# Squares summed over the channels: four identity matmuls on TensorE in three of four layers, in place of a reduction on VectorE

## The chip, the cores and the metric

One Trainium2 chip, one of its cores. The metric is the device time of one execution in microseconds (us), the median of several executions.

## The reference, cut to what matters

Four layers of the same family act on an image `x` of 128 x 128 positions with 32 channels. Each layer normalizes over the image, projects to two gated operands, multiplies them over one axis of the image for each channel, normalizes that product over the channels, projects it and adds the result to `x`:

```python
def _ln(x, g, b):
    mu = jnp.mean(x, axis=-1, keepdims=True)
    var = jnp.mean(jnp.square(x - mu), axis=-1, keepdims=True)
    return (x - mu) * jax.lax.rsqrt(var + EPS) * g + b
...
AT = jnp.einsum('bqrc,bkrc->bqkc', Q, K)
AT = _ln(AT, g_out, b_out)
return (AT @ wv1 + bv1) * V
...
x = x + _L0_conv_ref(_gn(x), ...)
```

The second, third and fourth layer differ in where the output gate is applied and in what is normalized, not in the product (`einsum`) and in the variance over its 32 channels, which is what this change is about.

## The kernel before, in words

The kernel is one hand-written program for each engine (PE = TensorE, DVE = VectorE, ACT = ScalarE, POOL = GpSimd, SP = SyncE for transfers); each runs its own list in the written order, and semaphores tie them together. No planner orders the work. All data stay in the core's own memory between the load of `x` and the store.

Each layer has a stage of eight chunks (group norm, centring, projection, gating), which fills `operands`, then the product stage, then a tail of eight chunks (normalize, turn back, project, gate, add to `x`).

In the product stage PE makes 32 products of 128 x 128, one for each channel, in eight banks of four channels (L1062). ACT copies each bank to `product` (L459) and squares it to `sq2` (L466). POOL adds up the squares of banks 0, 1, 2, 4 and 5 elementwise (`POOL_SQUARES`, L349): its four additions leave `sq2_sum`, 128 rows, 128 positions `i` and the four channels `c` of a bank side by side, c innermost. DVE sums over channels: `sums` (L792) the product of banks 0 to 5, `squares` (L796) the squares of banks 3, 6 and 7, and L813 what POOL left. PE adds the product of the last two banks itself, eight matmuls into `sum_ps` (L1069). So mean and variance of each position come together on DVE:

```python
n_pool = mark(vector.tensor_reduce(part[:, 1, 1], sq2_sum[:, ...], AX.X, ALU.add))   # L813
...
n_mean = mark(vector.scalar_tensor_tensor(now, total, -1.0 / C ** 2, total, ALU.mult, ALU.mult))
squares(7, part[:, 1, 2])
vector.wait_ge(dve, n_mean)
n_both = mark(vector.scalar_tensor_tensor(now, total_sq, 1.0 / C, now, ALU.mult, ALU.add))
```

L817 and L819 add the totals (helper line L799), L824 makes `n_mean`, L827 `n_both`, L832 adds the squares of bank 7 in two halves (`last_step`), L836 clips, and then follow the steps of the inverse root (L537 to L551, or L562 to L577 in the layers with `ROOT_IN_PSUM`) and the normalizing multiplications `norm_product` (L862).

PE meanwhile runs, right behind L1069, the last five output gates (`project_gate`, L1034, five gates of two passes each); in the first layer the twelve small matmuls of `output_weights` (L938, L941) stand before them. ACT turns these into gates (L415). Then PE waits for the first normalized chunks and turns them back (`normed_back`, L1106), ACT copies or scales them (L492; in the third layer L488), and PE projects (L1115; third layer L1122). In the second layer the gate is made from the product, so no gates stand behind L1069.

In the third layer (`GATE_FIRST`) DVE also writes the mean (L822) as soon as the total is there, and POOL subtracts it from `product` (L363). POOL adds the results to `x` (L372) in every layer, one chunk after the other.

Of the kernel before, what the change touches and what calls it, by code (L numbers as in the profile page):

```python
# [33 lines left out]
ALU = mybir.AluOpType  # L34
ACT = mybir.ActivationFunctionType
AX = mybir.AxisListType

P = 128
N = 128
C = 32  # L40
# [10 lines left out]
CB = C // NB  # L51
LAYERS = 4
SQ = 4
POOL_SQUARES = (0, 1, 2, 4, 5)
PE_SUMS = 2
POOL_NORMS = (3, 0, 0, 3)
EARLY_GATES = 3

# [21 lines left out]
def build(nc, x_d, mask_d, const_d, w_in_d, w_out_d, vec_d, bias_d, out_d):  # L80
    with ExitStack() as ctx:
        def sb(name, shape, dt=F32):
            return ctx.enter_context(nc.sbuf_tensor(name, shape, dt))

        def sem(name):
            return ctx.enter_context(nc.semaphore(name))
# [9 lines left out]
        ident, average, own_bd, centre = (const[:, P * n:P * (n + 1)] for n in range(4))  # L96
# [33 lines left out]
        part = sb("part", [P, 2, 4, N])  # L130
        sums2 = sb("sums2", [P, 2, 2, N])
        var2 = sb("var2", [P, N])
# [23 lines left out]
        sq2_sum = sig[:].rearrange("p h b o -> p h (b o)").rearrange("p h (i c) -> p h i c", c=CB)  # L156


        ps = ctx.enter_context(nc.psum_tensor("ps", [P, 8, CH], F32))
# [5 lines left out]
        last_ps = ps[:, 6:8]  # L165
        shift_ps = ps[:, 0, P * GATE_FIRST.index(True):]
        sum_ps = ps[:, 1, N:2 * N]
        raw_ps = ps[:, 6]

        s_const, s_w_in, s_w_out = sem("s_const"), sem("s_w_in"), sem("s_w_out")  # L170
# [9 lines left out]
        dve = sem("dve")  # L180
# [22 lines left out]
        s_prod_sum = sem("s_prod_sum")  # L203
        s_prodsb = sem("s_prodsb")
        s_part_sq = sem("s_part_sq")
        s_sq2 = sem("s_sq2")
        s_w_g = sem("s_w_g")
        s_w_bias = sem("s_w_bias")
# [28 lines left out]
        def parts_bank(l):  # L237

            bank = ps[:, 0 if GATE_FROM_PRODUCT[l] else 3]
            return [bank[:, N * n:N * (n + 1)] for n in (1, 2, 3, 0)]  # L240
# [50 lines left out]
        def _(pool):  # L291
# [34 lines left out]
            for l in range(LAYERS):  # L326
# [23 lines left out]

                for t in range(T - POOL_NORMS[l], T):
                    if t == T - POOL_NORMS[l]:
                        pool.wait_ge(s_rs2_pool, sum(n > 0 for n in POOL_NORMS[:l + 1]))
                    i = slice(IC * t, IC * (t + 1))
# [167 lines left out]
        def _(vector):  # L522
            done = [0]

            def mark(ins):
                done[0] += 1
                ins.then_inc(dve, 1)
                return done[0]
# [4 lines left out]
            def root_step(n, v, w, to, ready=None):  # L533

                guess, square, term, step = w
                if n == 0:
                    ins = vector.tensor_scalar(guess.bitcast(I32), v.bitcast(I32), -0.5, GUESS, ALU.mult, ALU.add)  # L537
                elif n == 1:
                    ins = vector.tensor_tensor(square, guess, guess, ALU.mult)
                elif n == 2:  # L540
                    ins = vector.tensor_tensor(term, square, v, ALU.mult)
                elif n == 3:
                    ins = vector.scalar_tensor_tensor(step, term, -STEP_A, guess, ALU.add, ALU.mult)
                elif n == 4:
                    ins = vector.tensor_tensor(square, step, step, ALU.mult)
                elif n == 5:
                    ins = vector.scalar_tensor_tensor(term, square, STEP_B ** 2, v, ALU.mult, ALU.mult)
                elif n == 6:
                    ins = vector.scalar_tensor_tensor(guess, term, -10.0 / 3.0, term, ALU.add, ALU.mult)
                else:  # L550
                    ins = vector.scalar_tensor_tensor(to, guess, 5.0, step, ALU.add, ALU.mult)  # L551
                if ready is not None:
                    ins.then_inc(ready, 1)
                else:
                    return mark(ins)
# [52 lines left out]
            for l in range(LAYERS):  # L608
# [36 lines left out]
                last_step = {}  # L645
# [142 lines left out]
                in_psum = parts_bank(l)  # L788

                def sums(first, end, to):  # L790
                    vector.wait_ge(s_prodsb, 2 * (NB * l + end) - 1)
                    return mark(vector.tensor_reduce(to, product[:, :, CB * first:CB * end], AX.X, ALU.add))  # L792

                def squares(b, to):
                    vector.wait_ge(s_prodsb, 2 * (NB * l + b + 1))
                    vector.tensor_reduce(to, sq2[:, b % SQ], AX.X, ALU.add).then_inc(s_part_sq, 1)  # L796

                def add(to, one, other):
                    return mark(vector.tensor_tensor(to, one, other, ALU.add))  # L799
# [5 lines left out]
                add(in_psum[1], part[:, 0, 0], in_psum[0])  # L805
                n = sums(4, NB - PE_SUMS, part[:, 0, 1])
                squares(6, part[:, 1, 0])
# [1 line left out]
                n_sum = add(sums2[:, 0, 1], part[:, 0, 1], in_psum[1])  # L809
                vector.wait_ge(s_part_sq, 3 * l + 2)  # L810
                n_sq = add(in_psum[2], part[:, 1, 0], in_psum[2])
                vector.wait_ge(s_sq2, (len(POOL_SQUARES) - 1) * (l + 1))
                n_pool = mark(vector.tensor_reduce(part[:, 1, 1], sq2_sum[:, len(POOL_SQUARES) % 2], AX.X, ALU.add))  # L813
                vector.wait_ge(dve, n_sum)
                vector.wait_ge(s_prod_sum, l + 1)
                total, total_sq = (sums2[:, n, 0] for n in range(2))
                n_total = add(total, sums2[:, 0, 1], sum_ps)  # L817
                vector.wait_ge(dve, n_pool)
                n_sq = add(total_sq, part[:, 1, 1], in_psum[2])  # L819
                vector.wait_ge(dve, n_total)  # L820
                if GATE_FIRST[l]:
                    vector.tensor_scalar(mean[:], total, 1.0 / C, None, ALU.mult).then_inc(s_mean, 1)  # L822
                now = in_psum[3] if ROOT_IN_PSUM[l] else var2[:]
                n_mean = mark(vector.scalar_tensor_tensor(now, total, -1.0 / C ** 2, total, ALU.mult, ALU.mult))  # L824
                squares(7, part[:, 1, 2])
                vector.wait_ge(dve, n_mean)
                n_both = mark(vector.scalar_tensor_tensor(now, total_sq, 1.0 / C, now, ALU.mult, ALU.add))  # L827

                halves = slice(0, N // 2), slice(N // 2, N)
                vector.wait_ge(s_part_sq, 3 * (l + 1))  # L830
                vector.wait_ge(dve, n_both)
                last_step = [mark(vector.scalar_tensor_tensor(now[:, i], part[:, 1, 2, i], 1.0 / C, now[:, i], ALU.mult,  # L832
                                                              ALU.add)) for i in halves]
                for h, i in enumerate(halves):
                    vector.wait_ge(dve, last_step[h])
# [7 lines left out]
                for n in range(0 if ROOT_IN_PSUM[l] else ROOT_STEPS):  # L843
                    for h, i in enumerate(halves):
                        vector.wait_ge(dve, last_step[h])
                        steps = [root2[:, k, i] for k in range(4)]
                        if n < ROOT_STEPS - 1:
                            last_step[h] = root_step(n, var2[:, i], steps, None)
                            continue
                        if h == 1 and POOL_NORMS[l]:  # L850
                            root_step(n, var2[:, i], steps, rs2[:, i], s_rs2_pool)
# [4 lines left out]
                def norm_product(t):  # L856
                    if t in (0, T // 2):
                        vector.wait_ge(s_rs2, 2 * l + 1 + t // (T // 2))
                    if GATE_FIRST[l]:
                        vector.wait_ge(s_centred, t + 1)  # L860
                    i = slice(IC * t, IC * (t + 1))
                    vector.tensor_tensor(z2[:, i], product[:, i], rs2_of_dve[:, i].unsqueeze(2).broadcast_to([P, IC, C]),  # L862
                                         ALU.mult).then_inc(s_z2, 1)
# [12 lines left out]
                for t in range(T):  # L876
# [6 lines left out]
                    else:  # L883
                        vector.wait_ge(s_out, outs(l) + t + 1)
                        if GATE_FROM_PRODUCT[l]:
# [3 lines left out]
                            else:  # L889
                                vector.wait_ge(s_xp_last, 1)  # L890
                        vector.scalar_tensor_tensor(chunk(y, t), out_ps[:, t % 2], out_shift[:, l:l + 1], chunk(gateT, t),  # L891
                                                    ALU.add, ALU.mult).then_inc(s_y, 1)
                    if t + at_once < T - POOL_NORMS[l]:
                        norm_product(t + at_once)
# [16 lines left out]
        def _(pe):  # L911
# [34 lines left out]
            for l in range(LAYERS):  # L946
# [110 lines left out]
                for b in range(NB):  # L1057
                    if b >= 4:
                        pe.wait_ge(s_prodsb, 2 * (NB * l + b - 3))
                    for c in range(CB):  # L1060
                        ch = CB * b + c
                        last = pe.matmul(in_ps[:, b % 4, N * c:N * (c + 1)], operands[:, C + ch], operands[:, ch],  # L1062
                                         start=True, stop=True)
                    last.then_inc(s_prod, 1)


                first = CB * (NB - PE_SUMS)
                for ch in range(first, C):
                    last = pe.matmul(sum_ps, operands[:, C + ch], operands[:, ch], start=ch == first, stop=ch == C - 1)  # L1069
                last.then_inc(s_prod_sum, 1)  # L1070


                if l == 0:
                    output_weights()
# [19 lines left out]
                def normed_back(t):  # L1094
                    by_dve = T - POOL_NORMS[l]
                    if t < by_dve:
                        pe.wait_ge(s_z2, T * l - sum(POOL_NORMS[:l]) + t + 1)
                    else:
                        pe.wait_ge(s_z2_pool, sum(POOL_NORMS[:l]) + t - by_dve + 1)
                    if GATE_FIRST[l] and t >= 4:  # L1100
                        pe.wait_ge(s_u, t - 3)
                    elif not GATE_FIRST[l] and t >= 2:
                        pe.wait_ge(s_z2T, T * l + t - 1)
                    for b in range(BL):
                        i0 = IC * t + G * b
                        last = pe.transpose(normed_bank(l, t)[:, N * b:N * (b + 1)], z2[:, i0:i0 + G], ident)  # L1106
                    last.then_inc(s_z2ps, 1)
# [85 lines left out]
```

## Time and profile before

| | |
|---|---|
| median of 3 executions | 300.19 us (299.85 to 300.22) |
| the profiled execution: its own time | 299.54 us |
| its span, first to last instruction | 297.7 us |
| PE busy (matmul) | 269.7 us, 91% |
| DVE busy | 242.1 us, 81% |
| ACT busy | 180.8 us, 61% |
| POOL busy | 139.7 us, 47% |
| granted clock of TensorE | full in all 40 slices |

Times in the rows below count from the start of the span. A row of the timeline is: start (us), length (us), engine, line, operation, out<-in, how many; in brackets how long the engine had been idle before it and who ended that. Lengths of matmuls overlap, as they are pipelined; the distance between two starts is what one costs. A matmul of f32 counts as two instructions (two passes), a transpose as one.

### The profile page before, as it was taken

To read this page: it belongs to the slowest core of one execution; us is meant where nothing else is said; L and a number is where in the kernel's file an instruction comes from. 1 tells how busy PE (TensorE), PEld (TensorE's weight loads), DVE (VectorE), ACT (ScalarE), POOL (GpSimd) and SP (SyncE) were. 2 spreads that over 40 slices of the span, in tenths; PEclk is the share of its full clock that TensorE was granted. 3 is DMA by queue.
4 is the path that set the end of the run, shared out by engine and by line. 5 is a ranking of instruction groups with operands and counts; after the bars stand their busy time and mean duration, and the time that the engine had idled before them with its cause. 6 is when DMAs were issued, how large, how long until landed. Compare 5 with 4: busy or idle time off the path is not lost.

```text
span 297.7 us, 4882 instructions
## 1 busy us (share of the span) xinstructions
PE 269.7 (91%) x1630; PEld 186.8 (63%) x1630; DVE 242.1 (81%) x744; ACT 180.8 (61%) x317; POOL 139.7 (47%) x125
## 2 busy tenths in 40 slices
PE   4999889999988997799999899899799899899894
PEld 2576676785555786684654678659354477669451
DVE  4589997698969997588687899857998799945964
ACT  1078656775336875487631697559592678669541
POOL 0114877437900569277590047836885000005385
PEclk9999999999999999999999999999999999999999
DMA  7500000000000000000000000000000000000015
GB/s 231 203 1 2 0 2 1 2 0 1 0 2 0 0 4 0 3 0 0 0 2 0 1 2 0 2 0 2 1 1 0 0 3 0 2 0 2 0 71 211
DMA packets 3049, 5.62 MB, mean 19 GB/s; under 512 B 465, under 2 KB 593, under 8 KB 3026
## 3 DMA queue, kind: packets, MB, share of 16 engines
q1 hardware_dynamic: 3026, 5.33, 5.0%
q8 instruction: 13, 0.21, 0.3%
q14 instruction: 10, 0.08, 0.1%
HBM read 3.23 MB, written 2.10 MB: 18 GB/s over the span
## 4 chain that ended last, share of the span: by engine, by line
PE 43%; DVE 41%; ACT 9%; issue 4%; DMA 1%; DVEq 0%
PE ps L1004 9%; DVE operands L691 7%; PE ps L1062 6%; PE ps L1115 6%; DVE rs L649 5%; DVE zp L684 4%; PE ps L915 4%; PE ps L976 3%; PE ps L1034 3%; PE ps L988 3%; ACT product L459 2%; DVE bn L871 2%; PE ps L1092 2%; ACT sq L466 2%; PE ps L1106 2%
## 5 line engine op out<-in xcount | busy, mean ns | idle before, releaser
L341 POOL TENSOR_TENSOR operands<-operands,mask 128x512 f32<-128x512 f32 x42 | 53.5, 1287 | 56.2 <-DVE operands L691 38.4
L1004 PE MATMUL ps<-w_operand,zT 64*128 64x256 f32 x512 | 66.1, 391 | 1.6 <-DVE operands L691 0.6
L1004 PEld LDWEIGHTS ps<-w_operand,zT 64*128 64x128 f32 x512 | 48.6, 186 | 12.7 <-issue 9.7
L691 DVE TENSOR_TENSOR operands<-ps,sig 128x512 f32<-128x512 f32 x64 | 42.9, 685 | 8.9 <-ACT sig L410 8.6
L410 ACT ACTIVATE sig<-ps 128x512 f32<-128x512 f32 x64 | 38.1, 596 | 19.3 <-PE ps L1004 19.2
L386 ACT ACTIVATE xg<-xT,gbias,gscale 128x512 f32<-128x512 f32 (+1 forms) x32 | 24.6, 780 | 35.2 <-DVE gbias L637 35.2
L372 POOL TENSOR_TENSOR xT<-xT,operands 128x512 f32<-128x512 f32 x28 | 35.8, 1285 | 3.9 <-DVE operands L891 2.6
L976 PE MATMUL ps<-const,xg 128*128 128x128 f32 x256 | 35.6, 285 | 2.1 <-ACT xg L386 1.1
L976 PEld LDWEIGHTS ps<-const,xg 128*128 128x128 f32 x256 | 30.7, 191 | 10.9 <-issue 4.3
L915 PE MATMUL ps<-xT 128*128 128x512 f32 x60 | 30.3, 641 | 4.0 <-DMA xT<-in_x 4.0
L1062 PEld LDWEIGHTS ps<-operands 128*128 128x128 f32 x256 | 29.0, 192 | 5.7 <-issue 5.2
L1062 PE MATMUL ps<-operands 128*128 128x128 f32 x256 | 29.5, 276 | 2.8 <-DVE operands L732 2.8
L349 POOL TENSOR_TENSOR sig<-sq 128x512 f32<-128x512 f32 x4 | 5.1, 1272 | 55.4 <-ACT sq L466 55.4
L403 ACT ACTIVATE zT<-ps,inv_c 128x512 f32<-128x512 f32 x32 | 21.9, 685 | 10.6 <-PE ps L988 10.5
L988 PE MATMUL ps<-const,zp 128*128 128x128 f32 x128 | 21.0, 285 | 7.6 <-DVE zp L684 5.2
L1106 PEld LDWEIGHTS ps<-const,operands 128*128 128x128 f32 x128 | 15.3, 141 | 18.3 <-issue 15.9
L891 DVE SCALAR_TENSOR_TENSOR operands<-ps,out_shift,gateT 128x512 f32<-128x512 f32 x24 | 18.0, 749 | 10.1 <-PE ps L1115 5.5
L1115 PE MATMUL ps<-zp,w_out 128*128 128x512 f32 x48 | 24.6, 605 | 0.7 <-ACT zp L492 0.7
L459 ACT ACTIVATE product<-ps 128x512 f32<-128x512 f32 x32 | 21.6, 674 | 5.8 <-PE ps L1062 5.8
L988 PEld LDWEIGHTS ps<-const,zp 128*128 128x128 f32 x128 | 13.5, 141 | 16.7 <-DVE zp L684 9.8
L492 ACT ACTIVATE zp<-ps 128x512 f32<-128x512 f32 x24 | 14.1, 597 | 15.0 <-PE ps L1106 15.0
L1034 PE MATMUL ps<-zT,w_gate 128*128 128x512 f32 x48 | 22.8, 608 | 0.0
(127 smaller groups left out, 458.0 us busy)
## 6 DMA issues: line engine op xcount, KB each, us to landing
xT<-in_x SPq DMA_DIRECT2D x8, 256.0 KB, 4.2
out<-xT SPq DMA_DIRECT2D x8, 256.0 KB, 2.0
w_in_raw<-in_w_in SPq DMA_DIRECT2D x1, 320.0 KB, 5.4
w_out_raw<-in_w_out SPq DMA_DIRECT2D x1, 320.0 KB, 5.8
const<-in_const SPq DMA_DIRECT2D x1, 259.0 KB
mask<-in_mask SPq DMA_DIRECT2D x1, 192.0 KB, 5.5
vec<-in_vec SPq DMA_DIRECT2D x1, 10.5 KB
bias_row<-in_bias SPq DMA_DIRECT2D x1, 2.5 KB
```

What stands on the lines that cost most here:

```text
L341: pool.tensor_tensor(half, half, m, ALU.mult).then_inc(s_masked, 1)
L372: pool.tensor_tensor(chunk(xT, t), chunk(xT, t), chunk(y, t), ALU.add).then_inc(s_xnew, 1)
L410: act.activation(sig[:, h].rearrange("p b (o k) -> p b o k", k=G), half_of(h, 1), ACT.Sigmoid).then_inc(s_sig, 1)
L459: act.activation(product[:, :, CB * b:CB * (b + 1)], bank.rearrange("p c i -> p i c"), ACT.Copy).then_inc(s_prodsb, 1)
L691: vector.tensor_tensor(to, half_of(h, 0), sig[:, h].rearrange("p b (o g) -> p b o g", g=G), ALU.mult).then_inc(s_op, 1)
L915: pe.matmul(bank, xT[:, 0:P], chunk(xT, 0), start=True, stop=True)
L976: last = pe.matmul(to, xg[:, p % 2, s], centre, start=True, stop=True)
L988: last = pe.transpose(zt_ps[:, N * b:N * (b + 1)], zp[:, p % 2, G * b:G * (b + 1)], ident)
L1004: last = pe.matmul(to, z, w_operand[own, l], start=True, stop=True)
L1034: pe.matmul(gate_bank(t), weights, chunk(zT, t), start=True, stop=True).then_inc(s_gate_ps, 1)
L1062: last = pe.matmul(in_ps[:, b % 4, N * c:N * (c + 1)], operands[:, C + ch], operands[:, ch], start=True, stop=True)
L1115: pe.matmul(out_ps[:, t % 2], w_out[:, l].rearrange("p g c -> p (g c)"), z2T[:, t % 2], start=True, stop=True).then_inc(s_out, 1)
```

## The change

In the first, third and fourth layer PE sums what POOL accumulated: four matmuls with the identity as the stationary operand, one for each channel `c` of the bank, accumulated into `sq_ps` (columns 0 to 127 of bank 5). They stand behind the eight matmuls of `sum_ps` and ahead of `output_weights` and the gates, and wait for POOL's last addition. DVE's L813 falls away in these layers; the reduction of bank 7 (`squares(7)`) moves up into its place, and `last_step` takes `sq_ps` in place of bank 7's sum. The intermediate variance lies in `var2` in these layers. The second layer keeps its order.

```diff
+PE_SQUARES = (True, False, True, True)
...
+        sq_ps = ps[:, 5, 0:N]
...
-                vector.wait_ge(s_sq2, (len(POOL_SQUARES) - 1) * (l + 1))
-                n_pool = mark(vector.tensor_reduce(part[:, 1, 1], sq2_sum[:, len(POOL_SQUARES) % 2], AX.X, ALU.add))
+                if PE_SQUARES[l]:
+                    squares(7, part[:, 1, 2])
+                    rest = part[:, 1, 2]
+                else:
+                    vector.wait_ge(s_sq2, (len(POOL_SQUARES) - 1) * (l + 1))
+                    rest = part[:, 1, 1]
+                    n_sq = mark(vector.tensor_reduce(rest, sq2_sum[:, len(POOL_SQUARES) % 2], AX.X, ALU.add))
...
-                vector.wait_ge(dve, n_pool)
-                n_sq = add(total_sq, part[:, 1, 1], in_psum[2])
+                vector.wait_ge(dve, n_sq)
+                if PE_SQUARES[l]:
+                    vector.wait_ge(s_part_sq, 3 * (l + 1))
+                n_sq = add(total_sq, rest, in_psum[2])
...
-                n_mean = mark(vector.scalar_tensor_tensor(now, total, -1.0 / C ** 2, total, ALU.mult, ALU.mult))
-                squares(7, part[:, 1, 2])
+                far = var2[:] if PE_SQUARES[l] else now
+                n_mean = mark(vector.scalar_tensor_tensor(far, total, -1.0 / C ** 2, total, ALU.mult, ALU.mult))
+                if not PE_SQUARES[l]:
+                    squares(7, part[:, 1, 2])
                 vector.wait_ge(dve, n_mean)
-                n_both = mark(vector.scalar_tensor_tensor(now, total_sq, 1.0 / C, now, ALU.mult, ALU.add))
+                n_both = mark(vector.scalar_tensor_tensor(far, total_sq, 1.0 / C, far, ALU.mult, ALU.add))
...
-                vector.wait_ge(s_part_sq, 3 * (l + 1))
+                if PE_SQUARES[l]:
+                    vector.wait_ge(s_pe_sq, sum(PE_SQUARES[:l + 1]))
+                    rest = sq_ps
+                else:
+                    vector.wait_ge(s_part_sq, 3 * (l + 1))
+                    rest = part[:, 1, 2]
...
+                if PE_SQUARES[l]:
+
+                    pe.wait_ge(s_sq2, (len(POOL_SQUARES) - 1) * (l + 1))
+                    for c in range(CB):
+                        last = pe.matmul(sq_ps, ident, sq2_sum[:, len(POOL_SQUARES) % 2, :, c], start=c == 0, stop=c == CB - 1)
+                    last.then_inc(s_pe_sq, 1)
```

## Rows read from the trace of the kernel before

**Rows 1.** The profile page: busy time of the engines, and the chain that ended last.

```profile
PE 269.7 (91%) x1630; PEld 186.8 (63%) x1630; DVE 242.1 (81%) x744; ACT 180.8 (61%) x317; POOL 139.7 (47%) x125
PE 43%; DVE 41%; ACT 9%; issue 4%; DMA 1%; DVEq 0%
```

**Rows 2.** Timeline of DVE, end of the fourth layer's product stage.

```profile
276.44 0.68 DVE L813 TENSOR_REDUCE part<-sig 128x128 f32<-128x512 f32 x1
...
277.43 0.28 DVE L824 SCALAR_TENSOR_TENSOR var<-sums 128x128 f32<-128x128 f32 x1
277.63 0.68 DVE L796 TENSOR_REDUCE part<-sq 128x128 f32<-128x512 f32 x1
278.23 0.28 DVE L827 SCALAR_TENSOR_TENSOR var<-sums,var 128x128 f32<-128x128 f32 x1
278.61 0.36 DVE L832 SCALAR_TENSOR_TENSOR var<-part,var 128x64 f32<-128x64 f32 x2
...
281.38 3.07 DVE L862 TENSOR_TENSOR operands<-product,ps 128x512 f32<-128x512 f32 x5
```

**Rows 3.** Timeline of PE, first layer, from the product's sums to the first projection.

```profile
61.11 1.95 PE L1069 MATMUL ps<-operands 128*128 128x128 f32 x16
62.90 0.83 PE L938 MATMUL ps<-w_scaled,const 128*128 128x128 f32 x6
...
64.42 4.56 PE L1034 MATMUL ps<-zT,w_gate 128*128 128x512 f32 x10
68.82 1.16 PE L1106 MATMUL ps<-const,operands 128*128 128x128 f32 x8
70.15 1.12 PE L1115 MATMUL ps<-zp,w_out 128*128 128x512 f32 x2 [0.17 <-ACT zp L492]
```

**Rows 4.** Timeline of DVE, first layer: the first normalizing multiplications.

```profile
67.99 3.07 DVE L862 TENSOR_TENSOR operands<-product,ps 128x512 f32<-128x512 f32 x5
```

**Rows 5.** Lines by form, DVE: busy time, mean ns of one, idle before.

```profile
L862 DVE TENSOR_TENSOR operands<-product,ps 128x512 f32<-128x512 f32 x26 | 16.4, 680 | 0.0
```

**Rows 6.** Timeline of PE, third and fourth layer: gates, then the first normalized chunks.

```profile
207.95 4.46 PE L1034 MATMUL ps<-zT,w_gate 128*128 128x512 f32 x10
214.16 2.36 PE L1106 MATMUL ps<-const,operands 128*128 128x128 f32 x16 [1.76 <-DVE operands L862]
...
276.28 4.46 PE L1034 MATMUL ps<-zT,w_gate 128*128 128x512 f32 x10
282.20 1.16 PE L1106 MATMUL ps<-const,operands 128*128 128x128 f32 x8 [1.46 <-DVE operands L862]
```

**Rows 7.** Timeline of ACT, third and fourth layer: last square, last gate, first copy.

```profile
212.44 0.60 ACT L415 ACTIVATE gateT<-ps 128x512 f32<-128x512 f32 x1 [0.26 <-PE ps L1034]
214.83 2.75 ACT L488 ACTIVATE ps<-ps,vec,g_root 128x512 f32<-128x512 f32 x4 [1.79 <-PE ps L1106]
...
275.61 0.78 ACT L466 ACTIVATE sq<-ps 128x512 f32<-128x512 f32 x1
...
280.78 0.60 ACT L415 ACTIVATE gateT<-ps 128x512 f32<-128x512 f32 x1 [0.26 <-PE ps L1034]
282.87 1.13 ACT L492 ACTIVATE zp<-ps 128x512 f32<-128x512 f32 x2 [1.49 <-PE ps L1106]
```

**Rows 8.** Timeline of DVE: an instruction that waits for the one before it.

```profile
85.32 0.16 DVE L620 TENSOR_SCALAR gvar<-ps 128x1 f32<-128x1 f32 x1 [0.41 <-PE ps L954]
85.52 0.15 DVE L623 TENSOR_SCALAR groot<-gvar 128x1 int32<-128x1 int32 x1
```

**Rows 9.** Timeline of POOL: last additions of squares (layers 1, 3, 4); third layer's sums.

```profile
60.14 2.70 POOL L349 TENSOR_TENSOR sig<-sig,sq 128x512 f32<-128x512 f32 x2 [0.25 <-ACT sq L466]
...
205.19 2.69 POOL L349 TENSOR_TENSOR sig<-sig,sq 128x512 f32<-128x512 f32 x2 [0.25 <-ACT sq L466]
...
218.30 8.92 POOL L372 TENSOR_TENSOR xT<-xT,operands 128x512 f32<-128x512 f32 x7 [0.83 <-ACT operands L496]
...
273.52 2.69 POOL L349 TENSOR_TENSOR sig<-sig,sq 128x512 f32<-128x512 f32 x2 [0.25 <-ACT sq L466]
```

More of the change, by code:

```diff
@@ L205, in build @@
         s_part_sq = sem("s_part_sq")
+        s_pe_sq = sem("s_pe_sq")
         s_sq2 = sem("s_sq2")
@@ L823, in _ @@
                 now = in_psum[3] if ROOT_IN_PSUM[l] else var2[:]
-                n_mean = mark(vector.scalar_tensor_tensor(now, total, -1.0 / C ** 2, total, ALU.mult, ALU.mult))
-                squares(7, part[:, 1, 2])
+                far = var2[:] if PE_SQUARES[l] else now
+                n_mean = mark(vector.scalar_tensor_tensor(far, total, -1.0 / C ** 2, total, ALU.mult, ALU.mult))
+                if not PE_SQUARES[l]:
+                    squares(7, part[:, 1, 2])
                 vector.wait_ge(dve, n_mean)
-                n_both = mark(vector.scalar_tensor_tensor(now, total_sq, 1.0 / C, now, ALU.mult, ALU.add))
+                n_both = mark(vector.scalar_tensor_tensor(far, total_sq, 1.0 / C, far, ALU.mult, ALU.add))
                 halves = slice(0, N // 2), slice(N // 2, N)
-                vector.wait_ge(s_part_sq, 3 * (l + 1))
+                if PE_SQUARES[l]:
[4 more added lines that the diff above has]
+                    rest = part[:, 1, 2]
                 vector.wait_ge(dve, n_both)
-                last_step = [mark(vector.scalar_tensor_tensor(now[:, i], part[:, 1, 2, i], 1.0 / C, now[:, i], ALU.mult,
+                last_step = [mark(vector.scalar_tensor_tensor(now[:, i], rest[:, i], 1.0 / C, far[:, i], ALU.mult,
                                                               ALU.add)) for i in halves]
```

## The prediction

> **What bounds the kernel now.** I began with the page's engine totals: no engine is full, and the chain that ended last is shared almost evenly by PE (43%) and DVE (41%) [rows 1]. So a microsecond of DVE counts only where DVE stands on the chain, and a microsecond given to PE is paid where PE stands on it. The change acts at one place, behind the product of three layers, so I then read the timelines of the five engines there, layer by layer.
>
> In the fourth layer DVE is the bound. It goes without a pause from L813 at 276.44 to L832 at 278.61 and through the inverse root to the first normalizing multiplication at 281.38 [rows 2], which takes 0.68 [rows 5] and ends at 282.06; PE starts L1106 at 282.20 after 1.46 us of idling for it [rows 6]. So DVE to PE takes 0.14. The third layer is the same, with 1.76 us of idling [rows 6]; the DVE pattern of rows 2 stands there too. Both layers have PE time to give, and are short of DVE time.
>
> In the first layer it is the other way round. Behind L1069, PE has the twelve matmuls of the output weights and then the gates, and runs without an idle entry from 61.11 to L1106 at 68.82 [rows 3]. DVE's first normalized chunk ends at 67.99 + 0.68 = 68.67 [rows 4, 5], visible to PE at 68.81: a tie, with PE full all the way. Time saved on DVE alone buys nothing here, and time added to PE is paid in full.
>
> **What the change costs and saves.** *On PE it adds* four f32 matmuls of 128 columns, eight passes, in three layers. A pass of that size costs (62.90 - 61.11) / 16 = 0.112 in the sums of the product [rows 3]; eight cost 0.90. They wait for POOL's last addition, which ends at 60.14 + 2.70 = 62.84 in the first layer, at 207.88 in the third and at 276.21 in the fourth [rows 9], while PE would have gone on at 62.90, 207.95 and 276.28 [rows 3, 6]. What POOL needs to wake PE no row shows: between nothing and, by the nearest case, the 0.14 of DVE. I take 0.14, as it is the one wake of PE by another engine's data that I measured here. The squares then start 0.07 to 0.08 late, and everything behind them on PE by D = 0.98 (lower end 0.90). Queued behind that wait are the output weights and the gates, and behind these ACT's gates (L415).
>
> One point of the price is open. These matmuls read every fourth word of what POOL left, while all matmuls of the trace read neighbouring words. The lower bound is the 0.112 of a unit step. The upper bound is the gate's pass, which runs over 512 words, the same stretch that a strided pass covers: (68.82 - 64.42) / 10 = 0.44 [rows 3]. I take 0.112, since both move 128 columns, and keep the rest for a rival. Here the Trainium skill speaks against the change: "Advanced Engine Details and Errata", section SBUF Cachelines, says that accesses which each fall in another 16-byte line are penalized, as two hits on a line are needed for full speed, and a step of four f32 words is just that. No row here shows such a read on PE; by the rule, read as half speed, the sum would be 302.5, by the row of the unit step 300.2.
>
> *On DVE it removes* a reduction. Before, L813 to L832 takes 278.61 - 276.44 = 2.17 [rows 2]. Now `squares(7)` stands in L813's place. It has the same size, and its input is there: ACT's last square ends at 275.61 + 0.78 = 276.39 [rows 7], 0.05 ahead of the 276.44 [rows 2]. So the stretch to L824 stays 0.99. But `squares(7)` had stood between `n_mean` and `n_both` and hidden that the second needs the first. They now follow directly: 0.28 for the first and a gap, which is 85.52 - 85.48 = 0.04 for a single wait [rows 8], so 0.32 instead of the 0.20 from 277.43 to 277.63. From `n_both` to L832 it stays 0.38, a gap of 0.10 for two waits [rows 2]. New sum 0.99 + 0.32 + 0.38 = 1.69, gain 0.48. With the gap of 0.10 it would be 0.42, with none 0.52; I take the single wait, because `n_both` has one.
>
> The new wait of L832 for PE costs nothing: `sq_ps` is ready at 276.35 + 0.90 + 0.16 (the last pass outlives its slot by 1.95 - 16 x 0.112, rows 3) = 277.41, and L832 comes at 278.13. The cover is 0.72; it would be gone if a pass cost 0.20. That L832 reads one operand from PSUM I cost at nothing, at worst the gap of 0.10 seen between dependent instructions. The buffer of POOL's sums is written next by the gating of the following layer, and bank 5 only in the tail, so neither holds anyone up. In the third layer the mean leaves DVE when it did before, and POOL, free 0.83 ahead of its next stage [rows 9], stays ahead when that comes 0.48 earlier. No transfer moves.
>
> **Layer by layer.** *Third:* L1106 could start at 214.16 - 0.48 = 213.68. PE is through with the gates at 207.95 + 4.40 (ten passes) + 0.97 = 213.32, ACT at 212.44 + 0.60 + 0.97 = 214.01 against the 214.83 - 0.48 = 214.35 of its next step [rows 6, 7]. Both in time: -0.48. *Fourth:* wanted 281.72 and 282.39; PE is through at 276.28 + 4.40 + 0.97 = 281.65 and ACT at 280.78 + 0.60 + 0.97 = 282.35 [rows 6, 7]. Just in time, with 0.07 and 0.04 to spare: -0.48. *First:* the 0.98 stand wholly on PE's path; L1106 moves to 69.80, ACT's copies and the projection (L1115, which waited for ACT [rows 3]) move as well: +0.98. The 0.48 of DVE are lost there, as PE is then late by more. *Second:* unchanged.
>
> Sum: 0.98 - 0.48 - 0.48 = +0.02, so 299.54 becomes 299.56. That profiled execution is 0.65 under the median of 300.19; carried over, I predict **300.2**. About 0.2% (0.6 us) is what a measurement of this kernel can tell from no change.
>
> **Rivals.** *A, slower: the step in memory halves the rate of the passes.* For it: each column comes from a place of its own, which no matmul here does. Against: at the granted 2.4 GHz 128 columns would be through in 0.053 at one per cycle, and a pass takes 0.112 [rows 3], so between two reads there may be time to spare. At 0.224 a pass D is 1.87. First layer +1.87. Third: ACT's gates end at 213.04 + 1.86 = 214.90 against 214.83, so +0.07 in place of -0.48. Fourth: 281.38 + 1.86 = 283.24 against 282.87, +0.37. Sum +2.3: 302.5. It decides from about 0.15 a pass (D = 1.29: the first layer pays 1.29, the fourth gains only 0.20, the third 0.48, together +0.6). At 0.44 a pass the same working gives +7.5, 307.7. The rule of the skill named above is this case.
>
> *B, faster: the first layer does not pay.* If PE had slack that the modelled ends of matmuls hide, the block is absorbed, and as DVE ties there the 0.48 might count a third time: between -0.96 and -1.44, 299.2 to 298.7. Against it: ten gate passes at an even 0.44 and no idle entry [rows 3].
>
> *C, no gain: the wait takes the reduction's place.* `squares(7)` is ready with 0.05 to spare. If ACT came 0.3 later, each gain would shrink to 0.18, and the sum is +0.6: 300.8. Nothing that the change does delays ACT before that square.
>
> **How the numbers follow.** The forecast gets 0.68. A gets 0.14: no row shows such a read, but a pass has that time to spare. B 0.12, C 0.06. The forecast's own range, with D from 0.90 to 0.98, gains of 0.42 to 0.52 and the scatter of the three executions, is 299.7 to 300.6. The range reaches to B's end and to C, and leaves out A and its surroundings: 298.7 to 300.9. Faster by over 0.2%: B's larger part and a little of the forecast, 0.12. Slower: A and a part of C, 0.17. Within: 0.71.
>
> **What would show it.** Right: in the third and fourth layer L813 is gone, L832 starts about 0.48 earlier against the last square, and L1106 follows DVE as before; in the first layer L1106 starts 0.98 later against L1069, without a pause of PE; eight passes spaced 0.112. Wrong: passes spaced wider (A); L1106 of the first layer less than 0.9 late (B); a gap ahead of `squares(7)` (C); or a gap ahead of L832, which would mean that PE's sum comes late; or L1106 of the fourth layer starting behind the gates and not behind DVE, as its margin is only 0.07.

## The result and the profile after

The changed kernel takes 302.07 us (median of 9) against 299.96 us for the kernel before (median of 9): ratio 1.0073, 95% interval 1.0057 to 1.0090. It is slower by 2.1 us; 300.2 was forecast, with a range up to 300.9. What happened is rival A, 302.5, in the first and fourth layer, and in the third a cost that the prediction had nowhere.

PE in the first layer, timeline (the line numbers have moved: L1086 is the old L1069, L1093 the new matmuls, L955 the old L938, L1051 the old L1034, L1129 the old L1106). It answers to [rows 3]:

```profile
61.13 1.95 PE L1086 MATMUL ps<-operands 128*128 128x128 f32 x16
62.92 2.07 PE L1093 MATMUL ps<-sig,const 128*128 128x128 f32 x8
64.81 0.85 PE L955 MATMUL ps<-w_scaled,const 128*128 128x128 f32 x6
65.58 0.82 PE L958 MATMUL ps<-vec,w_out_raw 32*128 32x1 f32 x6
66.34 4.56 PE L1051 MATMUL ps<-zT,w_gate 128*128 128x512 f32 x10
70.73 1.04 PE L1129 MATMUL ps<-const,operands 128*128 128x128 f32 x8
```

From the first new matmul to whatever follows it, 64.81 - 62.92 = 1.89 us pass for the eight passes. In the trace each pass starts 0.23 after the one before; only the first takes longer, 0.29, as it still waits for POOL. (The 0.236 of the expectations below is 1.89 / 8, with that wait in it.) The eight matmuls in the line above are of the same size and take 0.112 a pass. PE has no pause, so everything behind is late by that block, up to the turn of the normalized chunks.

The new line in all three layers (first line weight loads, second line matmuls; min/median/max of one in ns, first and last start in us), and who waited for it:

```profile
L1093 PEld LDWEIGHTS ps<-sig,const x24: 186/208/209, 62.9 to 279.9; 128*128 128x128 f32 x24
L1093 PE MATMUL ps<-sig,const x24: 406/407/465, 62.9 to 280.1; 128*128 128x128 f32 x24
...
  DVE var L849: 0.7, 2
```

The profile gives such a pass a length of 407 ns, and 275 ns to a pass of the product. DVE now waits for PE twice, 0.35 each, ahead of L849 (the old L832); about 0.10 of that is the gap which stands there without a wait too.

DVE in the third layer, timeline, with the start of POOL's subtraction (L366). It answers to [rows 2]:

```profile
210.02 0.68 DVE L799 TENSOR_REDUCE part<-sq 128x128 f32<-128x512 f32 x1
...
211.14 0.28 DVE L835 SCALAR_TENSOR_TENSOR var<-sums 128x128 f32<-128x128 f32 x1
211.30 2.10 POOL L366 TENSOR_TENSOR product<-product,mean 128x512 f32<-128x512 f32 x2 [1.51 <-DVE mean L832]
211.46 1.04 DVE L839 SCALAR_TENSOR_TENSOR var<-sums,var 128x128 f32<-128x128 f32 x1
212.60 0.36 DVE L849 SCALAR_TENSOR_TENSOR ps<-ps,var 128x64 f32<-128x64 f32 x2
...
215.53 2.47 DVE L879 TENSOR_TENSOR operands<-product,ps 128x512 f32<-128x512 f32 x4
```

`squares(7)` stands in L813's place and L835 and L839 follow at the forecast distance of 0.32. But L839, `n_both`, takes 1.04 us. In the first and fourth layer the same instruction takes 0.29 (fourth layer):

```profile
279.61 0.29 DVE L835 SCALAR_TENSOR_TENSOR var<-sums 128x128 f32<-128x128 f32 x1
279.93 0.29 DVE L839 SCALAR_TENSOR_TENSOR var<-sums,var 128x128 f32<-128x128 f32 x1
280.57 0.36 DVE L849 SCALAR_TENSOR_TENSOR var<-ps,var 128x64 f32<-128x64 f32 x2 [0.35 <-PE ps L1093]
```

There POOL is idle; in the third layer it has begun to subtract the mean 0.16 earlier. PE of the third and fourth layer and ACT of the fourth, to be held against [rows 6, 7]:

```profile
211.75 4.47 PE L1051 MATMUL ps<-zT,w_gate 128*128 128x512 f32 x10
216.36 2.36 PE L1129 MATMUL ps<-const,operands 128*128 128x128 f32 x16
...
280.36 4.47 PE L1051 MATMUL ps<-zT,w_gate 128*128 128x512 f32 x10
284.67 1.04 PE L1129 MATMUL ps<-const,operands 128*128 128x128 f32 x8
...
284.87 0.60 ACT L418 ACTIVATE gateT<-ps 128x512 f32<-128x512 f32 x1 [0.26 <-PE ps L1051]
285.36 1.08 ACT L495 ACTIVATE zp<-ps 128x512 f32<-128x512 f32 x2
```

In the fourth layer the idle time of [rows 6] is gone: L1129 starts behind the gates, not behind DVE, and ACT goes from its last gate straight to the copy, as in rival A. In the third layer PE still waits for DVE: the first normalized chunk ends at 215.53 + 0.68 = 216.21, and L1129 starts 0.15 later.

To divide the loss among the layers I take, in each trace, the stretch from ACT's first copy of the product (L459, after L462) to the first normalization of the next layer (L386, after L389), in the fourth layer to the start of DVE's last addition to `x` (L905, after L922). For the first layer after:

```profile
55.08 0.60 ACT L462 ACTIVATE product<-ps 128x512 f32<-128x512 f32 x1 [1.17 <-PE ps L1079]
...
88.80 1.31 ACT L389 ACTIVATE xg<-xT,gbias,gscale 128x256 f32<-128x256 f32 x2 [8.04 <-DVE gbias L640]
```

and before:

```profile
55.06 0.60 ACT L459 ACTIVATE product<-ps 128x512 f32<-128x512 f32 x1 [1.19 <-PE ps L1062]
...
86.87 1.30 ACT L386 ACTIVATE xg<-xT,gbias,gscale 128x256 f32<-128x256 f32 x2 [8.04 <-DVE gbias L637]
```

33.72 - 31.81 = +1.91. The fourth layer ends before and after with

```profile
294.27 0.90 DVE L905 TENSOR_TENSOR xT<-xT,operands 128x512 f32<-128x512 f32 x1
...
296.76 0.91 DVE L922 TENSOR_TENSOR xT<-xT,operands 128x512 f32<-128x512 f32 x1
```

and begins at 268.44 and 270.63: 26.13 - 25.83 = +0.30. All layers, and the runs of the next section:

| against the stretch before (us) | first (31.81) | third (32.18) | fourth (25.83) |
|---|---|---|---|
| forecast | +0.98 | -0.48 | -0.48 |
| rival A | +1.87 | +0.07 | +0.37 |
| the change | +1.91 | +0.27 | +0.30 |
| e1 unit reads | +0.99 | +0.28 | -0.48 |
| e2 unit reads, mean in PSUM | +0.99 | -0.47 | -0.48 |
| e4 channel outermost everywhere, PE in the third and fourth | +1.06 | +0.26 | +0.27 |
| e5 banks in rows, not the first layer | 0.00 | -0.48 | -0.48 |
| e6 banks in rows, all three | +0.98 | -0.48 | -0.49 |

The change's three layers add up to 2.48; the two profiled executions, 302.04 and 299.54, differ by 2.50, the medians by 2.1.

### The profile page after: what moved, and what is told of

It is laid out like the page before. It is cut to its first block, busy times and chain, and to the rows that moved or that the text cites. A ratio compares the mean times of both kernels' runs of the same rounds, so it can differ in the third digit from the quotient of the medians.

```text
span 300.2 us, 4930 instructions
## 1 busy us (share of the span) xinstructions
PE 275.2 (92%) x1654; PEld 192.2 (64%) x1654; DVE 241.2 (80%) x741; ACT 180.7 (60%) x317; POOL 139.8 (47%) x125
## 4 chain that ended last, share of the span: by engine, by line
PE 48%; DVE 39%; ACT 7%; issue 4%; DMA 1%; DVEq 0%
PE ps L1021 9%; PE ps L1079 8%; DVE operands L694 7%; PE ps L1138 5%; DVE rs L652 5%; PE ps L1051 5%; DVE zp L687 4%; PE ps L932 4%; PE ps L993 3%; PE ps L1005 3%; DVE bn L888 2%; PE ps L1115 2%; DVE operands L908 2%; PE ps L1129 2%; PE ps L1086 2%
## 5 line engine op out<-in xcount | busy, mean ns | idle before, releaser
L389 ACT ACTIVATE xg<-xT,gbias,gscale 128x512 f32<-128x512 f32 (+1 forms) x32 | 24.6, 780 | 35.2 <-DVE gbias L640 35.2
L462 ACT ACTIVATE product<-ps 128x512 f32<-128x512 f32 x32 | 21.6, 675 | 5.7 <-PE ps L1079 5.7
L1129 PEld LDWEIGHTS ps<-const,operands 128*128 128x128 f32 x128 | 15.5, 141 | 14.6 <-issue 12.6
L1051 PE MATMUL ps<-zT,w_gate 128*128 128x512 f32 x48 | 22.8, 608 | 0.0
```

What stands on the lines that cost most here:

```text
L389: act.activation(xg[:, p % 2, first:], chunk(xT, p)[:, first:], ACT.Identity, bias=gbias[:], scale=gscale[:]).then_inc(s_xg, 1)
L1051: pe.matmul(gate_bank(t), weights, chunk(zT, t), start=True, stop=True).then_inc(s_gate_ps, 1)
```

## The experiments

Theory S: the step in memory sets the price of a pass. Theory L: `n_both` of the third layer stood behind POOL because both its operands lie in SBUF. Their rivals stand in the expectations.

**e1, unit reads.** The sums are of other positions than the reference's.

```diff
-  last = pe.matmul(sq_ps, ident, sq2_sum[:, len(POOL_SQUARES) % 2, :, c], ...)
+  last = pe.matmul(sq_ps, ident, sq2_sum[:, len(POOL_SQUARES) % 2, N // CB * c:N // CB * (c + 1)].rearrange("p i c -> p (i c)"), ...)
```

> The four matmuls read 128 neighbouring words each (the first quarter of the positions with all their channels, and so on) in place of every fourth word, so the squares that PE adds are those of other positions; number and size of the matmuls stay. Theory S (the step in memory sets the price of a pass): a pass falls from 0.236 us to 0.112, the first layer pays 0.98 in place of 1.93, the fourth gains 0.48, the third pays about 0.28, because n_both there took 1.04 us in place of 0.28 beside POOL; sum +0.8 us, ratio 1.0026. Rival T (something else about these matmuls makes them dear, the accumulation into one bank or the identity as stationary operand): passes stay at 0.236 and the ratio at 1.007.

Ratio 1.0027 (1.0012 to 1.0042). Third layer of this run, PE:

```profile
209.27 1.15 PE L1093 MATMUL ps<-sig,const 128*128 128x128 f32 x8
210.25 2.31 PE L1051 MATMUL ps<-zT,w_gate 128*128 128x512 f32 x5
```

The block takes 0.98 in place of 1.89, with the same count, size, stationary operand and bank. S holds, T falls. The first and the fourth layer come to the forecast, with +0.99 and -0.48; the third stays at +0.28 although PE is now early enough and idles for DVE, with L839 still at 1.04:

```profile
210.86 1.04 DVE L839 SCALAR_TENSOR_TENSOR var<-sums,var 128x128 f32<-128x128 f32 x1
...
215.76 2.36 PE L1130 MATMUL ps<-const,operands 128*128 128x128 f32 x16 [1.05 <-DVE operands L879]
```

**e2, the same with the mean in PSUM.**

```diff
-  n_mean = mark(vector.scalar_tensor_tensor(far, total, -1.0 / C ** 2, total, ALU.mult, ALU.mult))
+  n_mean = mark(vector.scalar_tensor_tensor(now, total, -1.0 / C ** 2, total, ALU.mult, ALU.mult))
...
-  n_both = mark(vector.scalar_tensor_tensor(far, total_sq, 1.0 / C, far, ALU.mult, ALU.add))
+  n_both = mark(vector.scalar_tensor_tensor(far, total_sq, 1.0 / C, now, ALU.mult, ALU.add))
```

> As the run before (squares of other positions), and n_mean goes to PSUM in the third layer, so that n_both there has one operand in SBUF and one in PSUM in place of two in SBUF. Theory L (DVE with two SBUF operands stood behind POOL's subtraction): L839 of the third layer falls from 1.04 us to 0.28 and the third layer gains 0.48; with the other two layers 0.98 - 0.48 - 0.48 = +0.02 us, ratio 1.000. Rival (the 1.04 us come from somewhere else, for instance from PE writing bank 5): L839 stays near 1.04 and the ratio stays that of the run before, 1.0026.

Ratio 1.0008 (0.9991 to 1.0024). Third layer, DVE:

```profile
210.80 0.29 DVE L835 SCALAR_TENSOR_TENSOR ps<-sums 128x128 f32<-128x128 f32 x1
211.12 0.29 DVE L839 SCALAR_TENSOR_TENSOR var<-sums,ps 128x128 f32<-128x128 f32 x1
```

1.04 became 0.29, and the third layer went from +0.28 to -0.47. PE's matmuls into bank 5 are the same as in e1, so that rival falls, and L holds: only the place of the intermediate, written by L835 and read by L839, differs.

**e3, other steps.** The sums are of other words than the reference's.

```diff
+  step = (2, 1, 3, 8)[l]
+  flat = sig[:].rearrange("p h b o -> p (h b o)")
-  last = pe.matmul(sq_ps, ident, sq2_sum[:, len(POOL_SQUARES) % 2, :, c], ...)
+  last = pe.matmul(sq_ps, ident, flat[:, c:c + step * (N - 1) + 1:step], ...)
```

> The four matmuls read with step 2 in the first layer, 3 in the third and 8 in the fourth, other words than the sums need. Theory S1 (a price for each column that comes from a place of its own, none where two neighbours share one): 0.112 a pass at step 2, 0.236 at step 8, between the two or 0.236 at step 3. Rival S2 (the price grows with the stretch that is swept): 0.15 to 0.17 at step 2, about 0.2 at step 3, 0.44 or more at step 8.

This kernel ran once (301.76 us), and only the lengths of the blocks are read from it. The three layers in order, each block with the line that follows it on PE:

```profile
63.48 1.18 PE L1095 MATMUL ps<-sig,const 128*128 128x128 f32 x8
64.50 0.83 PE L955 MATMUL ps<-w_scaled,const 128*128 128x128 f32 x6
...
209.54 1.63 PE L1095 MATMUL ps<-sig,const 128*128 128x128 f32 x8
211.00 1.46 PE L1051 MATMUL ps<-zT,w_gate 128*128 128x512 f32 x3
...
278.15 2.10 PE L1095 MATMUL ps<-sig,const 128*128 128x128 f32 x8
280.07 1.47 PE L1051 MATMUL ps<-zT,w_gate 128*128 128x512 f32 x3
```

| step, words | 1 (e1) | 2 | 3 | 4 (the change) | 8 |
|---|---|---|---|---|---|
| block of eight passes, us | 0.98 | 1.02 | 1.46 | 1.89 | 1.92 |
| from pass to pass behind the first, us | 0.11 | 0.11 to 0.12 | 0.17 | 0.23 | 0.23 |

With two reads in each group of four words a pass costs next to nothing more than at a unit step, with one about double, and from there the step does not matter: S1. Step three fits too: there four reads fall into three groups, and if each group costs as much as two reads at a unit step, a pass costs 6/4 of the unit price; measured is 0.17 / 0.112 = 1.5. S2 with its 0.44 a pass falls, and with it the upper bound of the prediction.

**e4, the channel outermost everywhere.** The third and fourth layer alone sum on PE.

```diff
-PE_SQUARES = (True, False, True, True)
+PE_SQUARES = (False, False, True, True)
-        sq2 = sb("sq2", [P, SQ, N, CB])
+        sq2 = sb("sq2", [P, SQ, CB, N])
...
-                vector.tensor_reduce(to, sq2[:, b % SQ], AX.X, ALU.add)
+                vector.tensor_reduce(to, sq2[:, b % SQ].rearrange("p c i -> p i c"), AX.X, ALU.add)
```

(ACT's square, `sq2_sum`, L813 and the matmul follow the new order; `n_mean` as in e2.)

> The whole computation. The squares are kept with the channel outermost, so that PE reads neighbouring words and DVE reduces with a step of 128 words; n_mean in PSUM in the third layer; only the third and fourth layer sum on PE. By my theory the passes cost 0.112 and both layers gain 0.48: -0.96 us, ratio 0.9968, if DVE reduces at a step as fast as before (0.68 us for 128x512). If DVE pays for the step as PE does, squares(3), (6) and (7) take about 1.3 us each and every layer loses 0.6 or more: ratio 1.005 or higher.

Ratio 1.0067 (1.0044 to 1.0090): slower. DVE's reductions of squares:

```profile
L799 DVE TENSOR_REDUCE part<-sq x8: 1027/1054/1070, 62.2 to 279.0; 128x128 f32<-128x512 f32 x8
```

1.05 in place of 0.68, not the 1.3 I had put there, but on the path in every layer: against before the first pays 1.06, the second 0.81, the third 0.26 and the fourth 0.27. PE's block of the third and fourth layer takes 0.98, as in e1. The step had only been moved from one engine to another.

**e5, rows only where PE reads them.** Of the five banks that POOL adds, and only in layers that sum on PE, the squares lie with the channel outermost; banks 3, 6 and 7 keep DVE's order. `n_mean` as in e2, and the first layer keeps its reduction on DVE.

```diff
-PE_SQUARES = (True, False, True, True)
+PE_SQUARES = (False, False, True, True)
+        sq2_rows = sq2[:].rearrange("p r i c -> p r (i c)").rearrange("p r (c i) -> p r c i", c=CB)
+        sum_rows = sig[:].rearrange("p h b o -> p h (b o)").rearrange("p h (c i) -> p h c i", c=CB)
...
+                    rows = PE_SQUARES[l] and b in POOL_SQUARES
-                    act.activation(sq2[:, b % SQ], bank.rearrange("p c i -> p i c"), ACT.Square)
+                    act.activation(sq2_rows[:, b % SQ] if rows else sq2[:, b % SQ],
+                                   bank if rows else bank.rearrange("p c i -> p i c"), ACT.Square)
...
-  last = pe.matmul(sq_ps, ident, sq2_sum[:, len(POOL_SQUARES) % 2, :, c], ...)
+  last = pe.matmul(sq_ps, ident, sum_rows[:, len(POOL_SQUARES) % 2, c], ...)
```

> The whole computation. Only the banks that POOL adds, and only in layers that sum on PE, are squared with the channel outermost, so that PE reads neighbouring words and DVE keeps its unit step; n_mean in PSUM in the third layer; the third and fourth layer alone sum on PE. If step, two operands in SBUF and the full PE of the first layer were all that was wrong: passes at 0.112 to 0.123, DVE's reductions at 0.68, both layers gain 0.48, -0.96 us in all, ratio 0.9968. Rival: the fourth layer's margin of 0.04 to 0.07 is used up by passes of 0.123 (0.09 more in all) and its gain is 0.4 or less, ratio 0.997 to 0.998.

Ratio 0.9965 (0.9950 to 0.9980), 298.93 us against 300.01 for the kernel before: faster. Both layers gain their 0.48. Fourth layer, PE and DVE:

```profile
275.52 1.15 PE L1097 MATMUL ps<-sig,const 128*128 128x128 f32 x8
276.51 4.46 PE L1055 MATMUL ps<-zT,w_gate 128*128 128x512 f32 x10
280.96 1.17 PE L1133 MATMUL ps<-const,operands 128*128 128x128 f32 x8
```

```profile
275.68 0.68 DVE L803 TENSOR_REDUCE part<-sq 128x128 f32<-128x512 f32 x1
...
277.38 0.36 DVE L853 SCALAR_TENSOR_TENSOR var<-ps,var 128x64 f32<-128x64 f32 x2
...
280.13 3.07 DVE L883 TENSOR_TENSOR operands<-product,ps 128x512 f32<-128x512 f32 x5
```

From the reduction to L853 it is 277.38 - 275.68 = 1.70; the prediction had worked out 1.69. DVE's first chunk ends at 280.13 + 0.68 = 280.81, and PE starts L1133 0.15 later, so it still waits for DVE. Its ten gate passes would have let it go on sooner: in the fourth layer of the change, where nothing else holds PE, L1129 comes 284.67 - 280.36 = 4.31 after the first of them, here 280.96 - 276.51 = 4.45. The margin is about 0.14, not the 0.07 of the prediction, and the rival (gain 0.4 or less) falls.

**e6, the same with the first layer.**

```diff
-PE_SQUARES = (False, False, True, True)
+PE_SQUARES = (True, False, True, True)
```

> As the run before, but with the first layer on PE too, as in the change. If the first layer is bound by PE, it pays 0.98 to 1.07 against the run before: +0.0 to +0.1 us against the kernel before, ratio 1.000. Rival B of the prediction (the first layer has slack on PE, or the 0.48 of DVE count there): the ratio falls to that of the run before or lower, 0.997 to 0.995.

Ratio 1.0015 (0.9997 to 1.0033), no change that the runs can tell, and the first layer pays 0.98 against before, although DVE's first normalization there comes 0.48 earlier in the stretch. Rival B falls: the first layer is bound by PE.

**e7, the change in the first layer alone.**

```diff
-PE_SQUARES = (True, False, True, True)
+PE_SQUARES = (True, False, False, False)
```

> The change as it is (step of four words), in the first layer alone. If the layers add up as their traces say, it pays 1.93 of the change's 2.5 us: ratio 1.0064. If the loss came mainly from the third and fourth layer, it is under 1.003.

Ratio 1.0062 (1.0038 to 1.0087), as the +1.91 of the table says. PE's block takes 1.89 here too:

```profile
63.41 2.07 PE L1093 MATMUL ps<-sig,const 128*128 128x128 f32 x8
65.30 0.85 PE L955 MATMUL ps<-w_scaled,const 128*128 128x128 f32 x6
```

(Only the first layer of this profile is read: from 218.0 to 221.4 us, in the third layer, the granted clock was 0.50, the lower of its two levels; in the six us before, PE was busy for 4.25.)

## Why the prediction was wrong

**The step that failed** is the price of a pass: "I take 0.112, since both move 128 columns". It is 0.23, the block 1.89 in place of 0.98, and e1 and e3 show that the step of four words alone makes it so. The two bounds, 0.112 and 0.44, held the truth, and the reason for the lower one was weak: equal columns say nothing of how they are fetched. Rival A had the mechanism, its place in the first and fourth layer and nearly its price (0.224), with a chance of 0.14 that was too small, as the one reason against it came from no row with such a read. Its total, 302.5 against 302.07, is in part luck: in the third layer the loss has another cause, below. The reason against it, that between two reads there may be time to spare, is true for a step of two and no further. The rule of the Trainium skill weighed there ("Advanced Engine Details and Errata", section SBUF Cachelines) is borne out by these runs: full speed with two hits in a line, about half with one (0.98 us for the block at step one, 1.89 at step four).

**A step that was missing**: the change keeps the intermediate variance in `var2` in all three layers. In the third this is a move out of PSUM, and I did not cost it. It gives `n_both` two operands in SBUF just when POOL reads SBUF as well, 1.04 us in place of 0.29 (e2). These 0.75 less the gain of 0.48 are the third layer's +0.27: DVE sets the pace there, in the change as in e1 (+0.28). For such an instruction the Trainium skill states a rule: by "SBUF — State Buffer", section Who interferes with whom, a DVE instruction with two SBUF inputs takes its second through a port that it shares with GpSimd, and the one that starts later waits for the other. The traces agree: L839 starts 0.16 after POOL's L366, of which two take 2.10, so the first ends near 212.35, and L839 ends at 212.50. POOL's second subtraction is held up in turn: it takes 1.10 us here and 1.05 in e2. Had the mean stayed in PSUM, PE and ACT would have been late by themselves, for +0.07 by rival A's working; no run has the step of four with the mean in PSUM.

**Cover gone.** The prediction said that L832's cover of 0.72 would be gone if a pass cost 0.20. At 0.23 DVE idles 0.35 for PE in the first and in the fourth layer, and there L849 comes 0.22 to 0.23 earlier against the first copy, not 0.48. That is not what bounds these two layers, as PE and ACT are later still.

**What held.** DVE's gain, 0.48 for a removed reduction less the gap that it had hidden: -0.47 in the third layer of e2. The first layer pays in full what PE is given: 0.98 forecast at the unit price, +0.99 in e1. POOL's wake of PE was taken at 0.14; in e1 the second pass starts 0.27 after POOL's last addition ends, which is a pass of 0.11 and a wake of 0.16. Rival B (the first layer does not pay) and rival C (`squares(7)` not ready) did not come: L799 starts without a pause in all three layers. The fourth layer's gain came out at 0.48 (e1, e2, e5). Its margin was put too small, as the gate's pass was taken as 0.44 from the first layer, where the first of the ten, behind the small matmuls, takes 0.53; the others take 0.43, so they are not even, as rival B's counter-argument had it, though that changes nothing here.

## What to carry to other kernels

Cost a matmul by how its moving operand lies in memory, not by its columns alone, and let the engine that writes a buffer put it in the order in which the engine on the critical path reads it, bank by bank if there are two readers (e5 against e4). Where a change moves an intermediate between PSUM and SBUF, look up who else reads SBUF at that moment; it may have lain in PSUM for that reason. And before moving work from one engine to another, ask it layer by layer: with unit reads the same edit gains 0.48 where the receiving engine waits and costs 0.98 where it is the bound.

## What the runs showed of the hardware

A pass of an f32 matmul over 128 columns costs nearly the same at a step of one and of two words (0.98 and 1.02 us for eight, the wait for POOL included), half as much again at three (1.46), and about double at four and at eight (1.89 and 1.92). A DVE instruction of 128x128 f32 with two operands in SBUF takes 1.04 us beside POOL's subtraction, 0.29 with POOL idle, and 0.29 beside POOL with one operand in PSUM. A DVE reduction of 128x512 f32 that reads with a step of 128 words takes 1.05 us in place of 0.68. ACT's square of a bank costs the same in either order: in e5, with the old order in the first and second layer and the new one for five banks of the third and fourth, it is 0.48 us in all of them from the start of a square to the start of the copy behind it.
